# Transposing y by DMA instead of by TensorE in pass 2 of a linear-attention block

## The chip, the cores and the metric

The kernel runs on one Trainium2 chip, as one program on all 8 cores. Each core takes one of the 8 sequences of the batch, 8192 tokens of 1024 features, and the cores exchange nothing. The time of a run is that of its slowest core, in device microseconds (us).

## The reference

```
xn  = layernorm(x)                                   # per token, 1024 features
q, k, v = xn@Wq+bq, xn@Wk+bk, xn@Wv+bv               # 16 heads of 64
q' = exp(q @ wq_feat);  k' = exp(k @ wk_feat)        # 256 features a head
context = sum over tokens of k'^T v;  k_sum = sum over tokens of k'
y   = (q' @ context) / (q' . k_sum + 1e-6)
out = x + y @ Wproj + bproj + xn @ (W + C V_r^T)^T + b
```

Sums over tokens run over all 8192 tokens of a sequence, so no y exists before every k' and v of the sequence has been made. The low-rank part C V_r^T is folded into W once, on the chip.

## The kernel before, in words

A tile is 512 tokens; there are 16 (`NT`). Each tile's 1024 features are handled in 8 parts (`p`) of 128, which is two heads. Pass 1 normalises a tile, stores it to a scratch tensor in HBM, transposes it by DMA (line 194, from the SBUF tensor `tok` into `xnT`, 128 tokens a time), and makes k, v, k' and the context sums. In pass 1's last tile the q groups of tiles 0 and 1 are made.

Pass 2 is the loop over `u` at the end of `blk.tensor`; one turn of it is called a slot here. It has 137 slots. In slot u TensorE runs, in this order: the q group of part (u-1)%8 of the tile two ahead (line 305, 8 matmuls of 512 columns, slots 1 to 112), the first half of an output group (`o_ffn`, line 315, 8 matmuls, for part number u-9), four transposes of y for part number u-2 (`y_trans`, line 419), the second half of the output group (`o_proj`, line 327, 8 matmuls against `yT`), the numerators and denominators of part number u-1 (`num`, line 407, 16 matmuls of 65 columns), and the q features of part number u (`q_feats`, line 392, 4 matmuls). Slots 0 to 8 have no output group, slots 129 to 136 have little else.

VectorE follows in its own written order: in slot u it divides (`y_div`, lines 633 to 647) and writes y token-major into `tok`, evicts q (`q_out`, line 624), copies the transposed y out of PSUM bank `pF[:, 0]` to `yT` (`yt_copy`, line 660), and evicts the output group into one of three buffers `osb` (`o_out`, line 670). ScalarE takes the four exponentials of a slot (line 779) out of the four banks `pF`, the first of which the transposes also use.

SyncE's queue issues, in a written order, the store of each output group (line 217), and once a tile the reload of a normalised tile from HBM, transposed on its way (`reload`, line 207). An instruction of this queue that has to wait holds back all that stands behind it. GpSimd issues the load of x for the residual, 2 MB a tile (line 265); tile s+2's waits for the last `o_out` of tile s.

`g_q` and `g_o` number the groups that share the two banks `pM`; a group waits for the eviction of the one two before it. `yT` and `xnT` are rings of two and five tiles.

Of the kernel before, what the change touches and what calls it, by code (L numbers as in the profile page):

```python
# [8 lines left out]
BF16 = mybir.dt.bfloat16  # L9
# [3 lines left out]
D = 1024  # L13
NTOK = 8192
NT = 16
T = 512
NP = 8
# [5 lines left out]


QLAST = 8 * (NT - 2)


def g_k(t, p):
# [3 lines left out]
def g_v(t, i):  # L32
    return 16 * (t - 1) + 2 * i + 1


def g_q(n, p):
    if n < 2:
        return 16 * 15 + 2 * p + n
    k = 8 * (n - 2) + p
    return 16 * 16 + k + max(k - 8, 0)  # L40


def g_o(s, p):
    j = 8 * s + p
    return 16 * 16 + min(j + 9, QLAST) + j


def build_nc():
# [17 lines left out]
    with es:  # L66
# [3 lines left out]
        def sem(name):  # L70
            return es.enter_context(nc.semaphore(name))
# [12 lines left out]
        xnT = [t[:] for t in xnT_] + [VX[:, 0:8 * T].rearrange("p (c t) -> p c t", c=8)]  # L84

        tokn = [tok[:], W3[:, 0:4, :]] + [tok[:]] * (NT - 2)
        yT = [W2[:, 4 * i:4 * i + 4, :].rearrange("p a (b t) -> p (a b) t", t=T) for i in range(2)]
        kt = [sb(f"kt{i}", [128, 8, T], BF16) for i in range(2)]
        fp = [sb(f"fp{i}", [128, 4, T], BF16) for i in range(2)]
# [20 lines left out]
        pM = es.enter_context(nc.psum_tensor("pM", [128, 2, T], F32))  # L110
        pF = es.enter_context(nc.psum_tensor("pF", [128, 4, T], F32))
        pC = es.enter_context(nc.psum_tensor("pC", [128, 2, T], F32))
        pT = pF[:, 0, :].bitcast(BF16)

        kbank = [pC[:, 0, :], pC[:, 1, :], pF[:, 2, :], pF[:, 3, :], pM[:, 0, :], pM[:, 1, :], pF[:, 0, :], pF[:, 1, :]]
        vbank = [pM[:, 0, :], pM[:, 1, :], pF[:, 0, :], pF[:, 1, :], pF[:, 2, :], pF[:, 3, :], pC[:, 0, :], pC[:, 1, :]]
# [46 lines left out]
        den_done = sem("den_done")  # L163
        rden_done = sem("rden_done")
        y_out = sem("y_out")
        tr_mm = sem("tr_mm")
        yt_out = sem("yt_out")
        blk = es.enter_context(nc.Block())

        def rows(d, s):  # L170
# [5 lines left out]
        @blk.sync  # L176
        def _(sp):
            for c in range(8):
                sp.dma_start(xt[c // 4][:, c % 4, :], d_x[128 * c:128 * (c + 1), :]).then_inc(x_first[c], 16)
            sp.dma_start(cst128[:], d_cst128).then_inc(c128_in, 16)  # L180
            sp.wait_ge(wk_in[7], 16)
            sp.dma_start(bvb[:], d_bv.partition_broadcast(128)).then_inc(bvb_in, 16)
            sp.wait_ge(wv_in[7], 16)
            for c in range(8):
                sp.wait_ge(xn_ready, c + 1)
                sp.dma_start(d_xn[128 * c:128 * (c + 1), :], tokn[c // 4][:, c % 4, :]).then_inc(xn_st[c // 4], 16)
            for n in range(2, NT):
                if n == 4:
                    sp.wait_ge(v0_mm, 8)
                elif n > 4:  # L190
                    sp.wait_ge(main_mm, g_v(n - 4, 7) + 1)
                for tc in range(4):
                    sp.wait_ge(xn_ready, 4 * n + tc + 1)
                    sp.dma_start_transpose(xnT[n % 4][:, :, 128 * tc:128 * (tc + 1)],
                                           tok[:, tc, :]).then_inc(xt_in[n % 4], 16)
                    sp.dma_start(d_xn[T * n + 128 * tc:T * n + 128 * (tc + 1), :],
                                 tok[:, tc, :]).then_inc(xn_st[n % 2], 16)

            def reload(n):
                sp.wait_ge(xn_st[n % 2], 64 * (n // 2 + 1))  # L200
                if n < 4:
                    sp.wait_ge(main_mm, g_v(n + 12, 7) + 1)
                elif n == 4:
                    sp.wait_ge(ctx_mm, 8 * NT)
                else:
                    sp.wait_ge(main_mm, g_o(n - 5, 7) + 1)
                sp.dma_start_transpose(xnT[n % 5], d_xn[T * n:T * (n + 1), :]).then_inc(xq_in[n % 5], 16)  # L207

            for n in range(5):
                reload(n)  # L210
            k = 0
            for s in range(NT):
                if s + 4 >= 5 and s + 4 < NT:
                    reload(s + 4)
                for p in range(NP):
                    sp.wait_ge(main_out, g_o(s, p) + 1)
                    sp.dma_start(d_outT[128 * p:128 * (p + 1), T * s:T * (s + 1)],
                                 osb[:, k % 3, :]).then_inc(out_st[k % 3], 16)
                    k += 1
            for i in range(3):  # L220
                sp.wait_ge(out_st[i], 16 * ((8 * NT - i + 2) // 3))

# [45 lines left out]
        def _(te):  # L268
# [49 lines left out]
            def o_proj(s, p):  # L318
                g = g_o(s, p)
                if g == g_o(0, 0):  # L320
                    te.wait_ge(wpj_in, 128)
                for hc in range(8):
                    if p == 0 and hc == 0:
                        te.wait_ge(yt_out, 8 * s + 7)
                    if p == 0 and hc == 7:
                        te.wait_ge(yt_out, 8 * s + 8)
                    mm = te.matmul(bank(g), W1[:, hc, 128 * p:128 * (p + 1)], yT[s % 2][:, hc, :],  # L327
                                   start=False, stop=(hc == 7))
                mm.then_inc(main_mm, 1)
# [51 lines left out]
            def q_feats(s, p):  # L381
                u = 8 * s + p
                if u == 0:
                    te.wait_ge(kexp_done, 4 * 8 * NT)
                else:
                    te.wait_ge(qexp_done, 4 * u)
                if u >= 2:
                    te.wait_ge(yt_out, u - 1)
                te.wait_ge(main_out, g_q(s, p) + 1)
                for fc in range(2):  # L390
                    for hh in range(2):
                        te.matmul(pF[:, 2 * hh + fc, :], wqf[64 * hh:64 * (hh + 1), 128 * fc:128 * (fc + 1)],  # L392
                                  kt[s % 2][64 * hh:64 * (hh + 1), p, :],
                                  start=True, stop=True).then_inc(qfeat_mm, 1)

            def num(u):
# [12 lines left out]
                                           ctxF[:, p, 65 * (2 * hh + fc):65 * (2 * hh + fc + 1)],  # L409
                                           start=(fc == 0), stop=(fc == 1))  # L410
                mm.then_inc(num_mm, 1)

            def y_trans(u):
                p = u % 8
                te.wait_ge(y_out, u + 1)
                if u + 1 < 8 * NT:
                    te.wait_ge(qexp_done, 4 * (u + 1) + 1)
                for tc in range(4):
                    tr = te.transpose(pT[:, 128 * tc:128 * (tc + 1)], tok[:, tc, 128 * p:128 * (p + 1)], idn)  # L419
                tr.then_inc(tr_mm, 1)  # L420

            def first_trans(c):
                te.wait_ge(xn_ready, c + 1)
# [36 lines left out]
            for t in range(1, NT + 1):  # L460
                for p in range(NP):
# [9 lines left out]
                    if u >= 1:  # L471
                        ctx(u - 1)
                    k_feats(t - 1, p)
            for u in range(8 * NT + 9):
                if 1 <= u <= QLAST:
                    q_group((u - 1) // 8 + 2, (u - 1) % 8)
                if u >= 9:
                    o_ffn((u - 9) // 8, (u - 9) % 8)
                if 2 <= u < 8 * NT + 2:
                    y_trans(u - 2)  # L480
                if u >= 9:
                    o_proj((u - 9) // 8, (u - 9) % 8)
                if u == 0:
                    ctx(8 * NT - 1)
                elif u <= 8 * NT:
                    num(u - 1)
                if u < 8 * NT:
                    q_feats(u // 8, u % 8)

        @blk.vector  # L490
        def _(ve):
# [135 lines left out]
            def y_div(u):  # L627
# [9 lines left out]
                    ve.wait_ge(y_out, u)  # L637
                ve.reciprocal(rden[:], den[:]).then_inc(rden_done, 1)  # L638
                ve.wait_ge(rden_done, u + 1)
                if u >= 8:  # L640
                    ve.wait_ge(tr_mm, u - 7)
                elif u == 0:
                    ve.wait_ge(xt_in[(NT - 1) % 4], 64 * ((NT - 3) // 4 + 1))
                    ve.wait_ge(xn_st[(NT - 1) % 2], 64 * 8)
                for b in range(2):
                    rd = rden[:, 4 * b:4 * (b + 1)].rearrange("p (r x) -> p r x", x=1).to_broadcast([128, 4, 64])
                    mul = ve.tensor_mul(tok[:, 2 * b:2 * b + 2, 128 * p:128 * (p + 1)].rearrange(  # L647
                        "p t (h x) -> p t h x", h=2),
                        units[:, b, :, 0:64].rearrange("p (t h) x -> p t h x", t=2),
                        rd.rearrange("p (t h) x -> p t h x", t=2))  # L650
                mul.then_inc(y_out, 1)

            def yt_copy(u):
                s, p = u // 8, u % 8
                ve.wait_ge(tr_mm, u + 1)
                if s >= 2:
                    ve.wait_ge(main_mm, g_o(s - 2, 7) + 1)
                elif u == 0:
                    ve.wait_ge(main_mm, g_v(NT - 1, 7) + 1)
                ve.tensor_copy(yT[s % 2][:, p, :], pT[:, 0:T]).then_inc(yt_out, 1)  # L660

            def o_out(s, p):
                g = g_o(s, p)
# [26 lines left out]
            for t in range(1, NT + 1):  # L690
                for p in range(NP):
# [9 lines left out]
                        ctx_add(u - 1)  # L701
                    if 9 <= u < 73:
                        fold_add(u - 9)
            for u in range(8 * NT + 9):
                if u == 0:
                    ctx_add(8 * NT - 1)
                if 2 <= u < 8 * NT + 2:
                    y_div(u - 2)
                if 1 <= u <= QLAST:
                    q_out((u - 1) // 8 + 2, (u - 1) % 8)  # L710
                if 2 <= u < 8 * NT + 2:
                    yt_copy(u - 2)
                if u >= 9:
                    o_out((u - 9) // 8, (u - 9) % 8)

        @blk.scalar
        def _(ac):
# [111 lines left out]
```

## Time and profile before

| | |
|---|---|
| three runs | 1486.58, 1486.59, 1655.68 us, median 1486.59 |
| profiled execution, its own time | 1480.9 us |
| its span, slowest core (core 1) | 1479.3 us |
| spans of the 8 cores | 1474.8 to 1479.3 us |
| mean granted TensorE clock of the cores | 0.997 to 0.999 of full speed |
| TensorE busy, matmuls | 1443.7 us, 98% |
| VectorE busy | 740.5 us, 50% |
| ScalarE busy | 550.1 us, 37% |
| share of the 16 DMA engines, queue 1 (SyncE) and 0 (GpSimd) | 26.5% and 21.5% |

The span is the time between the first and the last instruction of a core; the execution's own time is 1.6 us more. The profile was taken on a quicker execution than the timed ones, by 5.7 us. All rows below are of core 1. Busy times of TensorE count each matmul from its start to its modelled end, and these overlap, so what an instruction costs there is better read from the starts in the chain that ended last.

### The profile page before, as it was taken

Reading aid. Unit: us, or ns where it says so; the run is one execution under the profiler, and the core shown is the slowest. Engines: PE = TensorE matmul, PEld = TensorE weight load, DVE = VectorE, ACT = ScalarE, POOL = GpSimd, SP = SyncE. Lnnn points to the kernel's source line nnn. Section 1 sums busy time; section 2 is a strip of 40 time slices with the busy share of each in tenths; the row PEclk is TensorE's granted clock in tenths of the full one; section 3 lists DMA queues with packets and bytes.
Section 4 is the critical chain, followed back from the end, with each engine's and each line's share of the span. In section 5 each row is a group of like instructions: output and inputs, shape, how many; then the busy total and the mean of one; then the engine's idle time right before and its main releaser. Section 6 shows DMA issues by size and latency. Waiting matters only on the chain.

```text
span 1479.3 us, 32136 instructions; the slowest of 8 cores (1474.8 to 1479.3 us)
## 1 busy us (share of the span) xinstructions
PE 1443.7 (98%) x11392; PEld 732.4 (50%) x11392; DVE 740.5 (50%) x1622; ACT 550.1 (37%) x1082; POOL 53.6 (4%) x84
## 2 busy tenths in 40 slices
PE   4999999999999999998999999999999999999999
PEld 2455555555555555444444444444444444444554
DVE  5466666666655553335444444444444444444442
ACT  2344444444444444444233233332333323323440
POOL 4000000000100000100000000000000000000000
PEclk9999999999999999999999999999999999999999
DMA  9947445544844434590076337347426624631331
GB/s 187 262 118 191 126 128 129 129 129 122 171 115 115 115 67 78 67 163 16 36 129 97 90 107 120 67 107 122 99 68 128 129 60 106 129 94 44 108 115 71
DMA packets 176441, 164.78 MB, mean 111 GB/s; under 512 B 129824, under 2 KB 129952, under 8 KB 176288
## 3 DMA queue, kind: packets, MB, share of 16 engines
q1 hardware_dynamic: 154272, 86.55, 26.5%
q0 software_dynamic: 22016, 76.19, 21.5%
q8 instruction: 97, 1.59, 0.4%
q14 instruction: 56, 0.46, 0.1%
HBM read 90.00 MB, written 50.33 MB: 95 GB/s over the span
## 4 chain that ended last, share of the span: by engine, by line
PE 94%; DMA 2%; issue 1%; SPq 1%; DVE 1%; ACT 1%; DVEq 0%; ACTq 0%; POOLq 0%
PE pM L305 15%; PE pM L282 15%; PE pM L315 14%; PE pM L327 14%; PE pM L294 14%; PE pF L343 5%; PE pF L392 5%; PE pC L367 4%; PE pC L407 4%; PE pF L419 2%; DMA outT<-osb 1%; DMA xt<-x 1%; SPq L207 1%; PE pF L439 1%; PE pF L455 0%
## 5 line engine op out<-in xcount | busy, mean ns | idle before, releaser
L779 ACT ACTIVATE fp<-pF 128x512 bf16<-128x512 f32 x512 | 264.4, 604 | 527.2 <-PE pF L392 527.2
L768 ACT ACTIVATE fp<-pF 128x512 bf16<-128x512 f32 x512 | 264.4, 604 | 304.0 <-PE pF L343 304.0
L327 PE MATMUL pM<-W 128*128 128x512 bf16 x1024 | 241.9, 379 | 0.0
L282 PE MATMUL pM<-xnT,W 128*128 128x512 bf16 x960 | 228.0, 380 | 0.3 <-DVE kt L586 0.3
L294 PE MATMUL pM<-W,xnT 128*128 128x512 bf16 x960 | 226.8, 379 | 0.0
L305 PE MATMUL pM<-xnT,W 128*128 128x512 bf16 x832 | 198.5, 383 | 0.0
L315 PE MATMUL pM<-xnT,W 128*128 128x512 bf16 x832 | 196.6, 379 | 0.0
L670 DVE SCALAR_TENSOR_TENSOR osb<-pM,bsum,xt 128x512 f32<-128x512 f32 x128 | 96.1, 751 | 182.3 <-PE pM L327 175.8
L586 DVE TENSOR_SCALAR kt<-pM,cst_sb 128x512 bf16<-128x512 f32 x120 | 90.1, 751 | 175.0 <-PE pM L282 174.9
L624 DVE TENSOR_SCALAR kt<-pM,cst_sb 128x512 bf16<-128x512 f32 x128 | 96.1, 751 | 116.7 <-PE pM L305 98.3
L294 PEld LDWEIGHTS pM<-W,xnT 128*128 128x128 bf16 x960 | 94.0, 98 | 113.2 <-issue 0.3
L327 PEld LDWEIGHTS pM<-W 128*128 128x128 bf16 x1024 | 95.1, 98 | 92.2
L282 PEld LDWEIGHTS pM<-xnT,W 128*128 128x128 bf16 x960 | 84.2, 98 | 110.7 <-issue 25.4
L305 PEld LDWEIGHTS pM<-xnT,W 128*128 128x128 bf16 x832 | 74.1, 98 | 116.9 <-issue 42.6
L315 PEld LDWEIGHTS pM<-xnT,W 128*128 128x128 bf16 x832 | 80.7, 98 | 99.4 <-issue 3.4
L660 DVE COPY W<-pF 128x512 bf16<-128x512 bf16 x128 | 54.3, 424 | 138.0 <-PE pF L419 138.0
L647 DVE TENSOR_TENSOR tok<-pC,rden 128x256 bf16<-128x256 f32 x256 | 96.8, 419 | 22.2 <-DVE rden L638 21.5
L595 DVE TENSOR_TENSOR VX<-pM,bvb 128x512 bf16<-128x512 f32 x120 | 82.3, 685 | 40.3 <-PE pM L294 37.0
L407 PEld LDWEIGHTS pC<-ctxF,fp 128*128 128x128 bf16 x2048 | 81.8, 98 | 30.7 <-issue 2.1
L367 PEld LDWEIGHTS pC<-VX,fp 128*128 128x128 bf16 x2048 | 79.7, 98 | 33.1 <-issue 3.4
L407 PE MATMUL pC<-ctxF,fp 128*128 128x65 bf16 x2048 | 86.2, 194 | 1.1 <-ACT fp L779 0.4
L367 PE MATMUL pC<-VX,fp 128*128 128x65 bf16 x2048 | 83.5, 194 | 2.7 <-ACT fp L768 2.7
(80 smaller groups left out, 852.3 us busy)
## 6 DMA issues: line engine op xcount, KB each, us to landing
xt<-xT POOLq DMA_DIRECT2D x16, 2048.0 KB, 17.3
outT<-osb SPq DMA_DIRECT2D x128, 256.0 KB, 2.1
xt<-x POOLq DMA_DIRECT2D x14, 2048.0 KB, 8.6
xn_scratch<-tok SPq DMA_DIRECT2D x60, 256.0 KB, 3.3
xt<-x SPq DMA_DIRECT2D x8, 512.0 KB, 10.7
osb<-wffnT POOLq DMA_DIRECT2D x16, 256.0 KB, 4.2
W<-wk POOLq DMA_DIRECT2D x8, 256.0 KB, 9.6
W<-wv POOLq DMA_DIRECT2D x8, 256.0 KB, 20.9
```

Source lines behind the costliest of these rows:

```text
L282: mm = te.matmul(bank(g), W1[:, dc, 128 * p:128 * (p + 1)], xnT[t % 4][:, dc, :], start=(dc == 0), stop=(dc == 7))
L294: mm = te.matmul(bank(g), xnT[t % 4][:, dc, 128 * tc:128 * (tc + 1)], W2[:, dc, 512 * half:512 * (half + 1)], start=(dc == 0), stop=(dc == 7))
L305: mm = te.matmul(bank(g), W3[:, dc, 128 * p:128 * (p + 1)], xnT[n % 5][:, dc, :], start=(dc == 0), stop=(dc == 7))
L315: te.matmul(bank(g), W4[:, dc, 128 * p:128 * (p + 1)], xnT[s % 5][:, dc, :], start=(dc == 0), stop=False)
L327: mm = te.matmul(bank(g), W1[:, hc, 128 * p:128 * (p + 1)], yT[s % 2][:, hc, :], start=False, stop=(hc == 7))
L367: mm = te.matmul(pC[:, u % 2, 65 * r:65 * (r + 1)], fp[u % 2][:, 2 * hh + tc // 2, FD * (tc % 2) + 128 * fc:FD * (tc % 2) + 128 * (fc + 1) ...
L407: mm = te.matmul(pC[:, tc // 2, 65 * r:65 * (r + 1)], fp[u % 2][:, 2 * hh + fc, 128 * tc:128 * (tc + 1)], ctxF[:, p, 65 * (2 * hh + fc):65 ...
L624: ve.tensor_scalar(kt[n % 2][:, p, :], pM[:, g % 2, :], bq[:, p:p + 1], None, ALU.add).then_inc(main_out, 1)
L647: mul = ve.tensor_mul(tok[:, 2 * b:2 * b + 2, 128 * p:128 * (p + 1)].rearrange("p t (h x) -> p t h x", h=2), units[:, b, :, 0:64].rearrang ...
L670: ve.scalar_tensor_tensor(osb[:, k % 3, :], pM[:, g % 2, :], bsum[:, p:p + 1], xr[s % 2][:, p, :], ALU.add, ALU.add).then_inc(main_out, 1)
L768: ac.activation(fp[u % 2][:, korder[k], :], pF[:, korder[k], :], AF.Exp).then_inc(kexp_done, 1)
L779: ac.activation(fp[u % 2][:, qorder[k], :], pF[:, qorder[k], :], AF.Exp).then_inc(qexp_done, 1)
```

## The change

TensorE no longer transposes y, and VectorE no longer copies it. Instead SyncE issues, for each half of a tile (4 of its 8 parts), four DMA transposes of 128 tokens by 512 features each, from token-major y in SBUF to `yT` in SBUF, each half with semaphores of its own. That is 128 DMA transposes in pass 2. Token-major y now has two tiles (`tok`, and a piece of `VX` that pass 1 no longer needs). Output groups run 12 slots behind instead of 9 (`LAG`), so pass 2 has 140 slots, and the two halves of an output group on TensorE follow each other with nothing between. The wait of the q features for `yt_copy` is gone.

```diff
+LAG = 12
 def g_q(n, p):
-    return 16 * 16 + k + max(k - 8, 0)
+    return 16 * 16 + k + max(k + 1 - LAG, 0)
 def g_o(s, p):
-    return 16 * 16 + min(j + 9, QLAST) + j
+    return 16 * 16 + min(j + LAG, QLAST) + j
+        ytok = [tok[:], VX[:, 4160:4160 + 4 * D].rearrange("p (c d) -> p c d", c=4)]
-        pT = pF[:, 0, :].bitcast(BF16)
...
+            def y_trans(s, half):                       # SyncE
+                sp.wait_ge(y_out, 8 * s + 4 * half + 4)
+                if s < 2 and half == 0:
+                    sp.wait_ge(main_mm, g_v(NT - 1, 7) + 1)
+                elif half == 0:
+                    sp.wait_ge(main_mm, g_o(s - 2, 7) + 1)
+                for tc in range(4):
+                    sp.dma_start_transpose(yT[s % 2][:, 4 * half:4 * half + 4, 128 * tc:128 * (tc + 1)],
+                                           ytok[s % 2][:, tc, 512 * half:512 * (half + 1)]
+                                           ).then_inc(yt_in[s % 2][half], 16)
+            for u in range(8 * NT + LAG):
+                if u % 8 == 5 and u < 8 * NT:
+                    y_trans(u // 8, 0)
+                if u % 8 == 1 and u >= 9 and u < 8 * NT + 8:
+                    y_trans(u // 8 - 1, 1)
+                if u >= LAG:
+                    k = u - LAG
+                    s, p = k // 8, k % 8
+                    if p == 0 and 1 <= s and s + 4 < NT:
+                        reload(s + 4)
                     sp.wait_ge(main_out, g_o(s, p) + 1)
                     sp.dma_start(d_outT[...], osb[:, k % 3, :]).then_inc(out_st[k % 3], 16)
...
 # TensorE, o_proj
-                    if p == 0 and hc == 0:
-                        te.wait_ge(yt_out, 8 * s + 7)
-                    if p == 0 and hc == 7:
-                        te.wait_ge(yt_out, 8 * s + 8)
+                    if p == 0 and hc % 4 == 0:
+                        te.wait_ge(yt_in[s % 2][hc // 4], 64 * (s // 2 + 1))
 # q_feats
-                if u >= 2:
-                    te.wait_ge(yt_out, u - 1)
-            def y_trans(u):
-                te.wait_ge(y_out, u + 1)
-                if u + 1 < 8 * NT:
-                    te.wait_ge(qexp_done, 4 * (u + 1) + 1)
-                for tc in range(4):
-                    tr = te.transpose(pT[:, 128 * tc:128 * (tc + 1)], tok[:, tc, 128 * p:128 * (p + 1)], idn)
 # the loop of pass 2
-                if u >= 9:
-                    o_ffn((u - 9) // 8, (u - 9) % 8)
-                if 2 <= u < 8 * NT + 2:
-                    y_trans(u - 2)
-                if u >= 9:
-                    o_proj((u - 9) // 8, (u - 9) % 8)
+                if u >= LAG:
+                    o_ffn((u - LAG) // 8, (u - LAG) % 8)
+                    o_proj((u - LAG) // 8, (u - LAG) % 8)
...
 # VectorE, y_div
-                if u >= 8:
-                    ve.wait_ge(tr_mm, u - 7)
+                if p == 0 and s >= 2:
+                    ve.wait_ge(yt_in[s % 2][0], 64 * (s // 2))
+                    ve.wait_ge(yt_in[s % 2][1], 64 * (s // 2))
-            def yt_copy(u):
-                ve.tensor_copy(yT[s % 2][:, p, :], pT[:, 0:T]).then_inc(yt_out, 1)
```

## Rows read from the trace of the kernel before

**Rows 1.** The page: TensorE's busy time, and the granted clock in 40 slices.

```profile
PE 1443.7 (98%) x11392; PEld 732.4 (50%) x11392; DVE 740.5 (50%) x1622; ACT 550.1 (37%) x1082; POOL 53.6 (4%) x84
...
PEclk9999999999999999999999999999999999999999
```

**Rows 2.** The chain that ended last, full slots: start us, us, what.

```profile
693.95 1.83 PE pM L305 x8
...
697.51 0.22 PE pF L419 x4
697.73 1.73 PE pM L327 x8
699.46 0.51 PE pC L407 x16
699.97 0.54 PE pF L392 x4
...
752.97 1.83 PE pM L305 x8
```

**Rows 3.** Groups by line and shape: busy us, mean ns, then idle before.

```profile
L419 PE MATMUL pF<-cstb_sb,tok 128*128 128x128 bf16 x512 | 49.5, 219 | 0.2 <-DVE tok L647 0.2
```

**Rows 4.** The chain in pass 1, one matmul of 128 columns between others.

```profile
218.26 0.06 PE pC L377
```

**Rows 5.** The chain at the start of pass 2: ends of slots 1 and 8.

```profile
659.68 1.85 PE pM L305 x8
...
687.40 1.83 PE pM L305 x8
```

**Rows 6.** Timeline of slots 1 and 2: start us, us, engine, what.

```profile
658.47 0.67 PE L407 MATMUL pC<-ctxF,fp 128*128 128x65 bf16 x16
...
659.08 0.60 PE L392 MATMUL pF<-kt,cstb_sb 64*128 64x512 bf16 x4
...
659.56 2.07 ACT L779 ACTIVATE fp<-pF 128x512 bf16<-128x512 f32 x4 [1.83 <-PE pF L392]
...
661.88 0.67 PE L407 MATMUL pC<-ctxF,fp 128*128 128x65 bf16 x16
...
663.03 0.61 PE L392 MATMUL pF<-kt,cstb_sb 64*128 64x512 bf16 x4 [0.48 <-DVE W L660]
```

**Rows 7.** The chain in slots 128 and 129.

```profile
1445.51 1.74 PE pM L327 x8
...
1448.78 0.77 DVE tok L647 x2
...
1449.68 0.38 PE pF L419 x4
1450.07 1.73 PE pM L327 x8
```

**Rows 8.** SyncE's DMA transposes in pass 1, SBUF to SBUF, 128x1024: ns held, landing.

```profile
L194 SPq DMA_TRANSPOSE xnT<-tok x56: 1216/1316/2525, 78.6 to 549.2; - x56
...
DMA to landing us min/median/max: 3.0/3.7/6.0
```

**Rows 9.** SyncE's reloads from 700 us on: ns held min/median/max, and landing.

```profile
L207 SPq DMA_TRANSPOSE xnT<-xn_scratch x9: 11277/17577/20338, 740.6 to 1266.4; - x9
...
DMA to landing us min/median/max: 15.0/19.9/26.2
```

**Rows 10.** SyncE's reloads of the whole run into the first four tiles.

```profile
L207 SPq DMA_TRANSPOSE xnT<-xn_scratch x13: 4328/17450/37166, 551.3 to 1266.4; - x13
```

**Rows 11.** The chain around one reload: eviction, reload held, store's landing.

```profile
896.36 0.76 DVE osb L670
...
897.67 11.28 SPq L207
...
909.04 16.66 DMA outT<-osb
```

**Rows 12.** Who waited for whom: us in total, times, longest us.

```profile
DVE osb L670 <- DMA outT<-osb: 6.5, 2, 4.5
...
PE pM L315 <- DVE osb L670: 1.4, 1, 1.4
```

More of the change, by code:

```diff
@@ L165, in build_nc @@
         y_out = sem("y_out")
-        tr_mm = sem("tr_mm")
-        yt_out = sem("yt_out")
+        yt_in = [[sem(f"yt_in{i}{j}") for j in range(2)] for i in range(2)]
         blk = es.enter_context(nc.Block())
@@ L210, in _ @@
                 reload(n)
[L211 to L215, printed above, removed]
+            def y_trans(s, half):
[18 more added lines that the diff above has]
+                        reload(s + 4)
                     sp.wait_ge(main_out, g_o(s, p) + 1)
@@ L218, in _ @@
                                  osb[:, k % 3, :]).then_inc(out_st[k % 3], 16)
-                    k += 1
             for i in range(3):
@@ L411, in num @@
                 mm.then_inc(num_mm, 1)
-            def y_trans(u):
-                p = u % 8
-                te.wait_ge(y_out, u + 1)
-                if u + 1 < 8 * NT:
-                    te.wait_ge(qexp_done, 4 * (u + 1) + 1)
-                for tc in range(4):
-                    tr = te.transpose(pT[:, 128 * tc:128 * (tc + 1)], tok[:, tc, 128 * p:128 * (p + 1)], idn)
-                tr.then_inc(tr_mm, 1)
             def first_trans(c):
@@ L473, in _ @@
                     k_feats(t - 1, p)
-            for u in range(8 * NT + 9):
+            for u in range(8 * NT + LAG):
                 if 1 <= u <= QLAST:
                     q_group((u - 1) // 8 + 2, (u - 1) % 8)
-                if u >= 9:
-                    o_ffn((u - 9) // 8, (u - 9) % 8)
-                if 2 <= u < 8 * NT + 2:
-                    y_trans(u - 2)
-                if u >= 9:
-                    o_proj((u - 9) // 8, (u - 9) % 8)
+                if u >= LAG:
+                    o_ffn((u - LAG) // 8, (u - LAG) % 8)
+                    o_proj((u - LAG) // 8, (u - LAG) % 8)
                 if u == 0:
@@ L639, in y_div @@
                 ve.wait_ge(rden_done, u + 1)
-                if u >= 8:
-                    ve.wait_ge(tr_mm, u - 7)
+                s = u // 8
+                if p == 0 and s >= 2:
+                    ve.wait_ge(yt_in[s % 2][0], 64 * (s // 2))
+                    ve.wait_ge(yt_in[s % 2][1], 64 * (s // 2))
                 elif u == 0:
@@ L646, in y_div @@
                     rd = rden[:, 4 * b:4 * (b + 1)].rearrange("p (r x) -> p r x", x=1).to_broadcast([128, 4, 64])
-                    mul = ve.tensor_mul(tok[:, 2 * b:2 * b + 2, 128 * p:128 * (p + 1)].rearrange(
+                    mul = ve.tensor_mul(ytok[s % 2][:, 2 * b:2 * b + 2, 128 * p:128 * (p + 1)].rearrange(
                         "p t (h x) -> p t h x", h=2),
@@ L651, in y_div @@
                 mul.then_inc(y_out, 1)
-            def yt_copy(u):
[L654 to L659, printed above, removed]
-                ve.tensor_copy(yT[s % 2][:, p, :], pT[:, 0:T]).then_inc(yt_out, 1)
             def o_out(s, p):
@@ L703, in _ @@
                         fold_add(u - 9)
-            for u in range(8 * NT + 9):
+            for u in range(8 * NT + LAG):
                 if u == 0:
@@ L710, in _ @@
                     q_out((u - 1) // 8 + 2, (u - 1) % 8)
[L711 to L714, printed above, removed]
+                if u >= LAG:
+                    o_out((u - LAG) // 8, (u - LAG) % 8)
         @blk.scalar
```

## The prediction

> **What bounds the kernel now.** I read the page first. TensorE is busy 98% of the span and its granted clock stands at nine tenths or more in every slice, that is at its upper level of 2.4 GHz; VectorE is at 50% [rows 1]. So work that leaves TensorE shortens the kernel, and work that leaves VectorE does nothing unless TensorE waits for it. The second view is the chain that ended last in pass 2. Nine full slots run from 693.95 to 752.97, 6.56 us each, with no wait in them, and each is a sum of TensorE pieces: q 1.83, first half of the output group 1.73, transposes 0.22, second half 1.73, numerators 0.51, features 0.54 [rows 2]. The third is the start of pass 2, where a slot has no output group. Seven slots from 659.68 to 687.40 take 3.96 each [rows 5], though their TensorE work is only 1.83 + 0.22 + 0.51 + 0.54 = 3.10: the timeline shows that the features wait for VectorE's copy of the transposed y [rows 6]. Last come the waits, where pass 2 shows little: VectorE waited twice for a store's landing, 6.5 us, and 1.4 us of it reached TensorE [rows 12].
>
> **What is removed: 512 transposes.** Their busy time is 49.5 us [rows 3]. That isn't what they cost, because each is counted to the end of its drain, which the next matmul overlaps. In the chain four of them take 0.22 us, 0.056 each [rows 2], and a single 128-column matmul in pass 1 takes 0.06 there [rows 4]. I take 0.222 us a slot; 49.5/128 = 0.39 is the upper end. In slots 12 to 112 that gives 101 x 0.222 = 22.4 us, in slots 113 to 127 15 x 0.222 = 3.3, in slot 128 0.2.
>
> The Trainium skill, "VectorE: DVE Perf Modes", section "The three transpose paths", puts a 128x128 bf16 transpose at 390 ns on TensorE; by that the 512 would cost 200 us, an estimate from that page. The chain's 0.056 us decides against it for a stream of them.
>
> In slot 129 the last part's transposes stand alone. Output half one ends at 1447.25 + 0.51 + 1.73 = 1449.49; then TensorE waits until 1449.68 and transposes 0.38 until 1450.07 [rows 7]. Removed: 0.6.
>
> **The start.** Without the copy a short slot is bound by ScalarE's loop: features start to first exponential 0.48 (659.08 to 659.56), four exponentials 2.07 (to 661.63), numerators start 0.25 later (661.88), next features 0.61 after that (658.47 to 659.08): 3.41 us [rows 6]. Bounds are 2.88, the TensorE work alone, and today's 3.96. Slots 2 to 8 now take 27.7 and slots 9 to 11 3 x 6.56 = 19.7, together 47.4. After the change slots 2 to 11 are all short, 10 x 3.41 = 34.1, and three output groups of 2 x 1.73 move to the end, 10.4: 44.5. Saved 2.9, between 8 and -3 by the bounds. VectorE's copies, 128 of them, are worth nothing beyond this; elsewhere TensorE's own work covers them.
>
> **Sum on TensorE:** 22.4 + 3.3 + 0.2 + 0.6 + 2.9 = 29.4 us.
>
> **What is added: 128 DMA transposes on SyncE's queue.** The nearest rows are pass 1's, SBUF to SBUF, twice as wide: they hold the queue 1.3 us each (1.2 to 2.5) and land 3.7 us after issue (3.0 to 6.0) [rows 8]. Upper end: a reload moves twice the bytes of a half tile and was held up to 37.2 us [rows 10], so a half tile might be held 18.6. The lower end is half of 1.3 each, 2.6 for four. I take 4 x 1.3 = 5.3 us with gaps, since this row is the same kind between the same memories. The new waits themselves are met early: on SyncE the wait for y stands ahead of the store of the same slot, and VectorE's division comes ahead of that store's eviction; VectorE's new wait before it overwrites token-major y is for transposes issued nine slots before. Three places must bear the DMAs.
>
> First, TensorE's wait for half one. y of the last part is written 2.3 us after the output group's end (1447.25 to 1449.55 [rows 7]). Counted from the same point, the fifth matmul of the second half of the group that needs it comes after 0.51 + 0.54 + 3 x 6.33 + 1.83 + 1.73 + 0.86 = 24.5 us. The last of the four transposes lands at 2.3 + 3 x 1.35 + 3.7 = 10.1. Covered, with 14 us to spare. At the end of the program the slots are shorter: 0.51 + 3 x 3.45 + 1.73 + 0.86 = 13.5 against 10.1, still covered by 3.4; with four holds of 2.5 it would be late by about 1.
>
> Second, reloads. They were issued 8 slots ahead of need, and will be 5 slots ahead, 5 x 6.33 = 31.7 us. The longest landing since 700 us was 26.2 [rows 9]. Covered, by 5.
>
> Third, the stores, queued behind both. Only three `osb` buffers exist. The first store after a reload (A) must have landed when VectorE wants its buffer, four slots after the last eviction before the reload: 896.36 + 4 x 6.56 = 922.6, which is reload + 24.9; it landed at 925.7, and 1.4 us reached TensorE [rows 11, 12]. With slots of 6.33 it is wanted at reload + 24.0, so such a case costs 0.9 more, on one or two of 11 reloads. TensorE has about 2 us of slack behind VectorE here (0.51 + 0.54 + 1.83 less the 0.75 of an eviction). The second store (B) is now behind the next tile's first four transposes: median hold 17.6, + 0.4, + 5.3, + 2.1 for its landing (stores land in 2.0 at best, longer beside a reload) = 25.4 after the reload. It is wanted at 24.0 + 6.3 = 30.3, and TensorE feels it from 32.3. The longest hold, 20.3, with four transposes of 2.5 gives 33: about 1 us late. So A and B may add 0 to 3 us on a core; I take 1.5.
>
> Total: 29.4 - 1.5 = 27.9 us. The profiled execution is 1480.9 with a span of 1479.3; its span should become 1451.4. The timed median is 5.7 us above the profiled execution, and I assume that this stays: 1486.6 - 27.9 = 1458.7 us, 1.9% less.
>
> **Rivals.**
>
> A, the forecast: transposes for nearly nothing, 1455 to 1463. For it: pass 1 has the same kind of DMA, as many bytes a tile, held 1.3 us and landed in 3.7 [rows 8]. Chance 0.54.
>
> B, the queue gives part of it back. Four transposes behind a reload are issued while the residual load of 2 MB is still moving, and hold SyncE at the long end, 10 us or more; then store B is late by 1 to 2 us on most of the 11 reloads, and A with it. 11 x 1.5 = 16 us: 1475 (1464 to 1482). For it: the reload itself is held 11 to 20 us there [rows 9] and only 4.3 where least [rows 10]. Against: by its end the congestion is mostly over. Chance 0.22.
>
> C, more is gained than the sum: short slots nearer their 2.88 and the present 1.4 us of waiting gone; 29.4 + 1.4 + up to 5 gives 1451 to 1455. Against: the ScalarE loop has no slack. Chance 0.12.
>
> D, slower. The four transposes behind a reload hold SyncE for Y us, and store B reaches TensorE late by 17.6 + 0.4 + Y + 2.1 - 32.3 = Y - 12.2, eleven times. The gain is eaten when that is 2.7 us, Y = 14.9 (3.7 each, 1.5 times the longest of pass 1), and it is over 2% slower from Y = 17.6. At the upper end, Y = 18.6, 11 x 6.4 = 70 us: 1486.6 - 29.4 + 70 = 1527 us.  For it: only that reload row of 37.2. Chance 0.09.
>
> The same page gives 1309 ns for a 128x128 transpose by DMA, and advises TensorE where PSUM will do. Sixteen blocks one after another would be 20.9 us a half tile, so this rule is rival D, at an estimated 1553 us. The trace speaks against it: eight blocks landed in 3.7 us, 0.46 each [rows 8].
>
> E, the change doesn't take effect as it says: the transposes land late at every tile for a reason that no row shows, or TensorE slows while a DMA writes `yT`; the gain is nil, 1487. Nothing speaks for it but that pass 2 hasn't had such a DMA yet. Chance 0.03.
>
> **How the numbers follow.** The prediction is A's. The range takes in C's middle and most of B: 1452 to 1478 leaves out D, E, the upper edge of B and the lower of C, some 0.2. A measurement of this kernel can tell about 2% from no change, and 2% less is 1456.9, inside A's range. About a half of A and nearly all of C lie apart from the rest there: faster by over 2% is 0.12 + 0.25 = 0.37; within 2% the rest of A, all of B and E, 0.54; slower 0.09.
>
> **What the next profile would show.** Full slots of 6.33 us in the chain, the two output halves 1.73 + 1.73 with nothing between. Short slots of 3.4, now ten, with the releaser ScalarE. Line 305 to 392 busy sums unchanged. The new transposes held 0.7 to 2.5 us each on SyncE. The waits of VectorE for stores a little above 6.5 us. The prediction is wrong if TensorE waits for `yT` or a reload at all, if line 670's waits for stores reach tens of us, if the short slots stay near 3.9, or if the removed transposes give back 0.39 a slot and not 0.22.

## The result, and the profile after

| | before | after |
|---|---|---|
| timed runs, median | 1491.95 us (4) | 1462.89 us (4; 1459.11 to 1469.69) |
| ratio to before | | 0.984, 95% interval 0.981 to 0.987 |
| the same kernel again, later | 1484.61 us (7) | 1462.11 us (4), 0.985, 0.9835 to 0.9865 |
| median of the eight cores' spans in the profiled execution | 1476.5 us | 1450.4 us |
| slowest core's span there | 1479.3 us | 1467.4 us |

The first median of before includes a disturbed run of 1655.68 us; the ratios leave such runs out. The kernel is 1.6% faster; 1.9% was forecast, and 1458.7 us stands against 1462.9. Two numbers have to be kept apart here, because the time is that of the slowest core. The first view is the span and mean granted clock of each core after the change (three of the eight; the others lie between 1448.4 and 1450.7):

```profile
core 0: 1467.4 us, clock 0.991
core 1: 1448.9 us, clock 0.998
...
core 6: 1455.3 us, clock 0.996
```

Core 1, on which the prediction worked, went from 1479.3 to 1448.9 us; 1451.4 was forecast. Cores 0 and 6 lie above the rest, and more than any did in the profile before, where the eight spans lay within 4.5 us.

A single profile carries an error of some us, and the record has the cores' spans of the timed executions too. Over those of the second session the median core took 1478.7 us before (7 executions) and 1451.9 after (4), and the slowest core lay 4.3 us above it before and 7.9 after. In two other sessions the median core of before took 1479.3 and 1478.2. So the profile of before, with its 1476.5, is of an execution that was quick by about 2 us.

The chain that ended last shows the middle of core 1's pass 2 (start us, us, what). It answers to [rows 2]; that both start at 693.95 is chance:

```profile
693.95 1.83 PE pM L321 x8
695.78 1.73 PE pM L331 x8
697.51 1.73 PE pM L341 x8
699.23 0.51 PE pC L419 x16
699.75 0.54 PE pF L404 x4
700.28 1.83 PE pM L321 x8
```

A full slot is 6.33 us (693.95 to 700.28) where it was 6.56. Lines 331 and 341, the two halves of an output group, follow each other, and the 0.22 us between them is gone.

The chain in the last of the short slots, which answers to [rows 6]:

```profile
690.01 0.58 PE pF L404 x4
...
690.92 1.58 ACT fp L770 x3
692.50 0.24 issue
692.74 0.67 PE pC L419 x16
693.41 0.54 PE pF L404 x4
```

Features to features is 3.40 us (690.01 to 693.41), and the chain goes through ScalarE's exponentials, no longer through a copy by VectorE.

SyncE's new transposes on core 1 (ns that one holds the queue, min/median/max, then first and last start; below them, us from issue to landing), beside [rows 8]:

```profile
L219 SPq DMA_TRANSPOSE W<-tok x64: 1174/1238/2257, 671.0 to 1377.0; - x64
L219 SPq DMA_TRANSPOSE W<-VX x64: 1174/1237/6428, 701.6 to 1413.1; - x64
...
DMA to landing us min/median/max: 2.3/2.5/17.0
```

TensorE waited for none of them on any core. What did grow are the waits for stores. From the waits of core 1, then of core 6 (us in total, times, longest), beside [rows 12]:

```profile
DVE osb L663 <- DMA outT<-osb: 8.0, 2, 5.0
...
PE pM L331 <- DVE osb L663: 0.5, 1, 0.5
```

```profile
DVE osb L663 <- DMA outT<-osb: 22.0, 4, 7.6
...
PE pM L331 <- DVE osb L663: 5.9, 3, 3.3
```

Over the eight cores VectorE's waits for stores average 5.3 us before, 13.7 after, and 19.5 in the profile of the repetition. Not all of that is the stores' lateness. Where no store is late, VectorE waits at the same place for TensorE, and longer after the change, since it no longer copies y in between. The first line is core 1's timeline before, the second after (start us, us, engine and what, then the wait and what ended it):

```profile
778.33 0.75 DVE L670 SCALAR_TENSOR_TENSOR osb<-pM,bsum,xt 128x512 f32<-128x512 f32 x1 [1.30 <-PE pM L327]
779.92 0.75 DVE L663 SCALAR_TENSOR_TENSOR osb<-pM,bsum,xt 128x512 f32<-128x512 f32 x1 [2.70 <-PE pM L341]
```

A wait for a late store holds these 1.3 or 2.7 us as well. Without them the 17 waits of before leave 2.5 us a core, the 23 after 6.0, and the 35 of the repetition 7.7.

Core 0 has one stall that belongs to none of this. It is in its waits, and in the busy time by stretch (us of the stretch, PE busy, PEld, DVE, ACT, POOL, then granted clock, DMA share, GB/s):

```profile
PE pC L419 <- issue: 13.2, 1, 13.2
```

```profile
655.00:660.00 5.00, 1.78 (x7) 0.60 (x5) 0.75 (x1) 0.62 (x2) 0.00 (x0) 0.84 1.25 46
660.00:665.00 5.00, 0.00 (x0) 0.00 (x0) 0.00 (x0) 0.00 (x0) 0.00 (x0) 0.50 1.31 50
665.00:670.00 5.00, 0.00 (x0) 0.00 (x0) 0.00 (x0) 0.00 (x0) 0.00 (x0) 0.50 1.41 69
670.00:675.00 5.00, 4.98 (x45) 2.56 (x47) 1.60 (x5) 2.06 (x4) 0.00 (x0) 0.70 0.70 158
```

No engine computes from 660 to 670 us, in slot 1, while the DMA engines are fully busy (the view's shares pass 1 here) and move 50 GB/s. The granted clock went from its upper level, 2.4 GHz, to half of it while TensorE idled. Shorter stalls put down to nothing stood a little earlier, in pass 1's last tile, before the change too: 2.4 us on core 1, at 624 us.

### The profile page after: what moved, and what is told of

Its sections match the earlier page's. It is cut to its first block, busy times and chain, and to the rows that moved or that the text cites. A ratio compares the mean times of both kernels' runs of the same rounds, so it can differ in the third digit from the quotient of the medians.

```text
span 1467.4 us, 30446 instructions; the slowest of 8 cores (1448.4 to 1467.4 us)
## 1 busy us (share of the span) xinstructions
PE 1419.5 (97%) x10880; PEld 704.0 (48%) x10880; DVE 687.6 (47%) x1494; ACT 550.1 (37%) x1082; POOL 53.5 (4%) x84
## 4 chain that ended last, share of the span: by engine, by line
PE 93%; DMA 2%; SPq 2%; issue 2%; ACT 1%; DVE 1%; ACTq 0%; DVEq 0%; POOLq 0%
PE pM L331 15%; PE pM L298 15%; PE pM L341 15%; PE pM L321 14%; PE pM L310 14%; PE pF L357 5%; PE pF L404 5%; PE pC L419 4%; PE pC L381 4%; SPq L208 1%; ACT fp L770 1%; DMA xt<-x 1%; DMA outT<-osb 1%; PE pF L442 1%; PE pF L458 0%
## 5 line engine op out<-in xcount | busy, mean ns | idle before, releaser
L341 PEld LDWEIGHTS pM<-W 128*128 128x128 bf16 x1024 | 100.4, 98 | 121.4 <-issue 1.1
L298 PEld LDWEIGHTS pM<-xnT,W 128*128 128x128 bf16 x960 | 84.2, 98 | 110.7 <-issue 25.4
L419 PE MATMUL pC<-ctxF,fp 128*128 128x65 bf16 x2048 | 86.7, 194 | 16.8 <-issue 13.2
L500 DVE BATCH_NORM_STATS2 bst<-xt 128x6 f32<-128x512 f32 x128 | 81.3, 679 | 5.0 <-DMA xt<-x 5.0
L404 PE MATMUL pF<-kt,cstb_sb 64*128 64x512 bf16 x512 | 78.3, 385 | 0.0
```

Of the source, the lines that this page charges most:

```text
L298: mm = te.matmul(bank(g), W1[:, dc, 128 * p:128 * (p + 1)], xnT[t % 4][:, dc, :], start=(dc == 0), stop=(dc == 7))
L419: mm = te.matmul(pC[:, tc // 2, 65 * r:65 * (r + 1)], fp[u % 2][:, 2 * hh + fc, 128 * tc:128 * (tc + 1)], ctxF[:, p, 65 * (2 * hh + fc):65 ...
```

## The experiments

Spans below are medians of the eight cores in the profiled execution, unless the slowest is named. Compare them with 1476.5 before, and with 1450.4 and 1451.2 in the two profiles after. Where it matters, the same median over all executions that the ratio rests on stands beside them; it is 1479.3, 1478.7 and 1478.2 for the kernel before in three sessions, and 1450.1 and 1451.9 for the changed one in two.

**The lag alone.** The kernel before, 12 slots of lag, three tiles of `yT`; the transposes stay on TensorE.

```diff
-    return 16 * 16 + min(j + 9, QLAST) + j
+    return 16 * 16 + min(j + LAG, QLAST) + j            # LAG = 12, the loops too
...
+        yT += [VX[:, 4160:4160 + 8 * T].rearrange("p (c t) -> p c t", c=8)]
```

> The kernel before with the output groups 12 slots behind instead of 9, and a third tile of transposed y so that this is possible; TensorE still transposes y and VectorE still copies it. My theory (the transposes' own 0.222 us a slot is the gain): full slots stay at 6.56 us, ten short slots of 3.96 take the place of seven and three full ones, so the span rises by 10 x 3.96 + 10.4 - 47.4 = 2.6 us; the median of the eight cores' spans goes from 1476.5 to about 1479, the time within 1% of before. Rival (the later start of the output groups is what helps): a median span near 1455, and full slots under 6.5 us.

Measured: 0.9997 of before, 0.9965 to 1.0029; median span 1482.2. The lag brings nothing. Its chain on core 3, with line 307 the q group and 317 the first output half:

```profile
696.83 1.85 PE pM L307 x8
700.78 1.83 PE pM L307 x8
702.61 1.73 PE pM L317 x8
...
707.34 1.83 PE pM L307 x8
```

Short slots are 3.95 us and full ones 6.56, as before. The span rose by 5.7 between the two profiles where 2.6 was expected, but that surplus is chance: over nine executions the median core took 1482.2, against 1479.3 before in the same session, 2.9 more.

**Four idle transposes a slot.** The changed kernel, with TensorE's work put back and nothing else.

```diff
+            def idle_trans(u):
+                if u + 1 < 8 * NT:
+                    te.wait_ge(qexp_done, 4 * (u + 1) + 1)
+                for tc in range(4):
+                    te.transpose(pT[:, 128 * tc:128 * (tc + 1)], idn, idn)
...
                     o_ffn((u - LAG) // 8, (u - LAG) % 8)
+                if 2 <= u < 8 * NT + 2:
+                    idle_trans(u - 2)
```

> The changed kernel with four 128-column transposes a slot put back on TensorE between the two halves of the output group, of a constant into the PSUM bank that they used before; nobody reads them and VectorE copies nothing. My theory: 0.222 us in each of the 117 slots that TensorE bounds, nothing in the short slots, which ScalarE's loop bounds at 3.40: +26 us, the median of the cores' spans from 1450.3 to about 1476. Rival 1 (an instruction costs its busy time, 0.39 us a slot of four): +46 us, 1496. Rival 2 (the gain came from the waits for the copy, not from the transposes): under +5 us, 1455 or less.

Measured: 0.999 of before, 0.996 to 1.002; median span 1480.3, +30 and +29 against the two profiles after. Over ten executions the median core took 1477.6, +28 and +26 against the executions after, where +26 was expected. The whole gain is gone. The chain on core 3 (line 322 the q group, 332 and 342 the output halves, 430 the idle transposes):

```profile
689.35 1.83 PE pM L322 x8
691.18 0.22 PE pF L430 x4
...
692.75 1.83 PE pM L322 x8
...
702.71 1.83 PE pM L322 x8
704.54 1.73 PE pM L332 x8
706.27 0.22 PE pF L430 x4
706.50 1.73 PE pM L342 x8
...
709.27 1.83 PE pM L322 x8
```

In a full slot they cost 0.22 (702.71 to 709.27 is 6.56). In a short slot they cost nothing: 3.40 (689.35 to 692.75), with four transposes in it. So TensorE's work doesn't bound those slots, and the chain there runs through ScalarE's exponentials. Neither rival's size fits: not the +46 of the busy times, nor under +5.

**Twice the DMA transposes.** Each set of four is issued first into a spare buffer, then as before.

```diff
+                for tc in range(4):
+                    sp.dma_start_transpose(dup[:, :, 128 * tc:128 * (tc + 1)],
+                                           ytok[s % 2][:, tc, 512 * half:512 * (half + 1)]
+                                           ).then_inc(dup_in, 16)
```

> The changed kernel in which each set of four DMA transposes is issued twice, first into a spare buffer, so that both SyncE's time and the bytes of these transposes double. My theory (the DMA transposes are nearly free because everything behind them has slack): each set holds SyncE 10 us instead of 5; the second store after a reload is late in some tiles, the waits of VectorE for stores rise from the 4 to 22 us of a core to 20 to 60, of which TensorE feels up to 10; the median span goes from 1450.3 to 1451 to 1460. Rival (the queue is already the limit, as in my case D): each added us of hold is paid, 11 tiles x 5 us, 1500 or more.

Measured: 0.989 of before, 0.981 to 0.997; median span 1462.5, +12. VectorE's waits for stores are 33 to 73 us a core, TensorE's behind them 1.9 to 14.8. From the waits of core 7:

```profile
DVE osb L671 <- DMA outT<-osb: 73.1, 15, 7.0
...
PE pM L349 <- DMA W<-VX: 1.3, 1, 1.3
```

The mechanism is the expected one. Its size is 2.5 us beyond the expected band for the span, and the waits go beyond their bands too (60 for VectorE, 10 for TensorE); TensorE also waits 0.4 to 1.6 us a core for transposed y. The rival's 55 us didn't come. So the store path had slack for the first set and little for the second.

**A lag of 10.**

```diff
-LAG = 12
+LAG = 10
```

> The changed kernel with the output groups 10 slots behind instead of 12. My theory: two short slots fewer, each 3.40 us long for 2.88 us of TensorE work, -1.0 us; the half tile lands 9 to 10 us after the end of the output group against 11.8 in full slots, so no wait there; at the end of the program it is needed at 6.6 and lands at 9, +2 to 3 us once; together within 2 us of the changed kernel's median span of 1450.3. Rival (the transposes need the 12 slots): TensorE waits for the transposed y at every tile, 1 us or more each, 1465 or more.

Measured in a single execution: median span 1460.2, about +10. From the waits of core 5:

```profile
PE pM L341 <- DMA W<-VX: 5.8, 2, 3.1
...
PE pM L341 <- DMA W<-tok: 3.2, 2, 2.9
```

My expectation missed, and so did the rival. TensorE waits for transposed y in four tiles, not at the end alone and not in all: near 696 us in the first tile, where slots are short, and near 1355, 1397 and 1436 us, where slots have no q group and take 4.6 us. In full slots nothing waits. I had worked out only full slots and the last tile. One effect is the other way round: VectorE's waits for stores are 0 to 4.5 us a core here, since the next tile's transposes no longer stand in the turn after a reload.

**The first two residual loads later.**

```diff
             for s in range(NT):
+                if s < 2:
+                    gp.wait_ge(qexp_done, 4 + 32 * s)
```

> The changed kernel in which the first two residual loads (2 MB each) are issued 40 and 70 us later: the first when pass 2's first exponentials are done, the second 8 slots after it, instead of both as soon as pass 1 no longer needs the buffers, beside the first reloads and the load of the last weights. Theory (TensorE's stalls of 2.6 to 13.2 us that the trace puts down to nothing, around the first slots of pass 2, are DMA congestion there): these stalls vanish on all cores, and the slowest core comes within 6 us of the median one. Rival (they come from the five reloads alone): cores with stalls of 2 us or more at that place remain, about 3 of 8.

Measured: 0.985 of before, 0.983 to 0.988, no change. No core has a stall of 1 us or more put down to nothing, but every core waits for transposed y once, in tile 0. From the waits of core 4:

```profile
PE pM L343 <- DMA W<-tok: 3.1, 1, 3.1
```

The second load now started at 684.6 us, just as tile 0's second set of transposes was in flight, and these landed 9.4 us later in the chain. The slowest core lies 12.8 us above the median one, where under 6 was expected, with store waits of up to 23.5 us in VectorE and 9.9 in TensorE behind them. The move took one congestion away and made another. That the stalls are absent from one profile is weak evidence, since four to six of the eight cores had none of over 1 us in the profiles before and after as well.

**Residual loads away from the reloads.**

```diff
-                    gp.wait_ge(main_out, g_o(s - 2, 7) + 1)
+                    gp.wait_ge(main_out, g_o(s - 1, 2) + 1)
```

> The changed kernel in which each later residual load waits for three more output groups, so that it no longer starts together with a reload. Theory (the reload and the stores behind it are late because two queues share the DMA engines there): the reloads hold SyncE 4 to 6 us instead of 14 and land in 7, VectorE's waits for stores fall from 4 to 22 us a core to under 2, TensorE's from up to 5.9 to 0; median span 1450.3 to about 1449, the slowest core 2 to 5 less. Rival (the reload is slow by itself): its hold stays above 12 us and the waits stay.

Measured: 0.980 of before, 0.978 to 0.982; median span 1447.1, slowest 1450.7. No core has any wait for a store. SyncE's reloads on core 4 from 730 us on (ns held, and us to landing), beside [rows 9]:

```profile
L208 SPq DMA_TRANSPOSE xnT<-xn_scratch x9: 3929/4104/5133, 742.6 to 1249.0; - x9
...
DMA to landing us min/median/max: 6.0/6.3/7.6
```

Residual loads gain as well: 2 MB land in 10.0 us on core 1 (median), against 15.5 in the changed kernel.

**Five output buffers.**

```diff
+        obuf = [osb[:, i, :] for i in range(3)] + [bvb[:, 0:T], bvb[:, T:2 * T]]
...
-                                 osb[:, k % 3, :]).then_inc(out_st[k % 3], 16)
+                                 obuf[k % 5]).then_inc(out_st[k % 5], 16)
```

> The changed kernel with five output buffers instead of three, nothing else moved. Theory (the store waits are all that the queue costs): VectorE's waits for stores go to 0 though holds and landings stay, median span 1450.3 to about 1449. Rival (what is late in these tiles is something else as well, the reload or the transposed y): TensorE then waits for one of them instead, and the span stays.

Measured: 0.980 of before, 0.976 to 0.984; median span 1446.3, slowest 1449.1. No wait for a store on any core, though on core 1 the reloads are held as long as ever:

```profile
L209 SPq DMA_TRANSPOSE xnT<-xn_scratch x9: 12552/17338/21907, 745.9 to 1252.6; - x9
...
DMA to landing us min/median/max: 20.4/21.4/26.2
```

Its interval just reaches the changed kernel's. Two independent ways to end the same wait give the same time: over three executions each the median core took 1447.1 with residual loads moved and 1446.7 here, 4.8 and 5.2 less than the 1451.9 of the changed kernel. The store waits were what the change left on the table, and no second wait stood behind them.

**The changed kernel again.**

> The changed kernel once more, unaltered, on the chip of the three others: median of the cores' spans 1450, time 0.984 of before within 0.003.

Measured: 0.985, 0.9835 to 0.9865; median span 1451.2. Core 4, which had the most store waits, shows how they arise. Its SyncE queue around one reload (start us, us held):

```profile
793.90 20.55 SPq L208 DMA_TRANSPOSE xnT<-xn_scratch  x1
814.54 0.53 SPq L234 DMA_DIRECT2D outT<-osb  x1
815.23 9.47 SPq L219 DMA_TRANSPOSE W<-VX  x4
824.80 7.93 SPq L234 DMA_DIRECT2D outT<-osb  x4
```

And its chain there:

```profile
814.54 9.95 DMA outT<-osb
824.58 0.76 DVE osb L663
```

The first store (A) is issued 20.6 us after the reload and lands 30.6 after it; four transposes then hold the queue 9.5 us, and the next store (B) is issued at 824.8. VectorE waited 9.4 us for A. Of its ten waits on this core seven are for A and end 24 to 31 us after a reload began, and three are for B and end 31 to 32 us after it. Over all cores A ended 29 of the 35 waits here (137 of 156 us), and in the first profile after 19 of 23 (96 of 110 us).

**All three measures together**, the second load now after the first output group:

```diff
+                if s == 0:
+                    gp.wait_ge(qexp_done, 4)
+                if s == 1:
+                    gp.wait_ge(main_out, g_o(0, 0) + 1)
```

> The changed kernel with five output buffers, residual loads that start three output groups after a reload, and the first two residual loads moved out of the crowded start, the second of them now only after the first output group, so that it can't meet tile 0's transposes as it did before. Theory: no store waits, no unexplained TensorE stalls of 1 us or more at the start of pass 2, no wait for transposed y; all cores within 4 us of 1446, time 0.975 to 0.979 of before. Rival (the two moves only shift the congestion, as the second load did when it was moved alone): TensorE waits for a DMA somewhere on most cores, 0.98 or more.

Measured: 1452.53 us, 0.977 of before, 0.973 to 0.981; spans 1445.4 to 1450.7, the last just beyond the 4 us about 1446 that were expected. This version beats both kernels, though its interval overlaps those of the two single measures. No store waits and no wait for y, but cores 1, 2 and 4 again have stalls of 2.0 to 3.5 us put down to nothing, at 624 to 639 us, where none of over 1 was expected; the first residual load is issued at 657 to 660 us there. So these don't come from the residual loads.

**The same move in the kernel before.**

> The kernel before with the residual loads three output groups later, as in the changed kernel's version. Theory (the store waits were small before the change and were mostly made by it): VectorE's waits for stores, 1.6 to 9.4 us a core, vanish, the median span falls by 0 to 1 us, the time is 0.996 to 1.000 of before; so of the 0.5% that this move gives the changed kernel most is the change's own cost. Rival (residual load against reload costs both kernels alike): 0.995 or less here too.

Measured: 0.9965 of before, 0.9943 to 0.9986; median span 1476.5, as before, and no store waits. That the median span didn't move is an effect of the quick profile before: over twelve and seventeen executions of one session the median core went from 1478.2 to 1476.3, 1.9 less where 0 to 1 was expected, and the slowest from 1485.2 to 1480.3. My expectation's band holds the ratio, but the conclusion written with it doesn't follow: the move gives the changed kernel 0.980 against 0.985, 8 us, and the kernel before 0.9965 against 1, 5 us, so half or more of it was there to be had before. The rival isn't excluded, with an interval that reaches 0.9943.

## Why the prediction was nearly right, and where it missed

**What bounds the kernel: shown.** Putting 0.22 us a slot of idle transposes back on TensorE takes the whole gain away; the lag alone brings none.

**The price of a transpose, 0.222 us a slot and not 0.39: shown**, by the chain after (6.33) and by the idle transposes (6.56 again, +26 to +28 us in all over the executions, not +46). A transpose by TensorE costs 0.056 us in this chain. By 390 ns apiece (the Trainium skill, "VectorE: DVE Perf Modes", "The three transpose paths") four would have been 1.56 us a slot, by an estimate from that table; that doesn't hold here.

**The start, 3.41 us a short slot: shown**, 3.40 measured.

**The sum, 29.4 us: shown where nothing else waits.** With residual loads moved away in both kernels, the median span goes from 1476.5 to 1447.1 between the profiles, and from 1476.3 to 1447.1 over the executions, 29.2. The two were measured in different sessions and on different chips, and medians of single executions differ by 2 to 4 us, so that it agrees to a few tenths is luck; that it agrees within a us or two isn't.

**The DMA transposes' own price: shown.** Held 1.24 us (1.3 taken), landed in 2.5 (3.7 taken); no wait for y, and none for a reload. The longest hold of one, 6.4 us, lies outside the 0.7 to 2.5 that the prediction looked for.

**The step that failed is the size of the store term, 1.5 us.** On the median core the stores cost the changed kernel about 5 us (1451.9 against 1447.1 and 1446.7 without their waits) and the kernel before 1.9 (1478.2 against 1476.3), so the change added some 3 there, and the median core got 26.8 us (1478.7 to 1451.9) of its 29.4. On unlucky cores it was more, and unlucky cores set the time. A core's wait for stores reached 46 us in one profile, TensorE's share 7; "tens of us" there was the prediction's own sign of being wrong.

Three things went into that. First, A, the store right behind a reload. I had it 0.9 us dearer, on one or two tiles, and looked more closely at B, the next one; but A made most of the waits. The eight cores of an execution have 88 such reloads. The median time from one to A's landing hardly moved: 21.5 us before, 21.0 and 22.4 after. What grew is the tail: A landed more than 26.9 us after the reload 2 times before, and 7 times in either profile after, with a longest of 30.5 against 28.8. Second, the four transposes behind a reload. 5.3 us was taken and the median is 6.0, but they took 9 us or more after 26 of 176 reloads, and 16.3 behind one held only 6.8 (core 1, 905 us), so the reload's traffic isn't over when its hold ends. Third, I read the spread of core 1 alone.

My reason for A, that shorter slots want it earlier, doesn't carry the growth. With idle transposes, where slots are 6.56 again, A landed later than that 11 times, and TensorE's waits behind late evictions, summed over the eight cores, are 30 us, against 21 and 23 in the two profiles after and 3 before. What makes the tail, though A stands ahead of the new transposes in the queue, stays open. That they share the DMA engines with A is only argued. For it: with the same lag and no DMA transposes the tail has 2 of 88, and with a lag of 10, where they are issued three turns after a reload and not one, none (longest 25.4). Against it: with five buffers it has 1 of 88, though the transposes stand right behind A there too.

Rival B named the path, transposes and late stores behind a reload, but had them at 10 us or more and late in most tiles, B before A, and at 1475 us put it too high.

**The assumption that the 5.7 us between timed and profiled executions stays** was never more than that, and it was luck that it did so little harm. The profiled execution after was the slowest of its four, so a profile may lie on either side; and the slowest core's distance from the median one grew from 4.3 to 7.9 us. The timed median fell by 23.7 us against the three runs known at the time (1486.6), 4.2 less than forecast.

**Rival D didn't come.** TensorE felt no such delay in most tiles. Its condition was that a set of four ends 32.9 us after the reload ahead of it began (17.6 + 0.4 + 14.9), on most of 11 tiles; the latest on any core, in both profiles after, ended 31.4 us after it. Sets of 14.9 us and more did come, up to 19.7, but only in one tile and behind reloads held 5 to 7 us. The Trainium skill, "VectorE: DVE Perf Modes", "The three transpose paths", has 1309 ns for a 128x128 transpose by DMA. By an estimate from that, the four blocks in one of these DMAs take 5.2 us; they landed in 2.5 us here, a fixed part included.

**Left open:** the 13.2 us stall of core 0 and its small relatives. They fall where the DMA engines are fullest. Delaying the first residual loads left none on eight cores in one profile and three in another. What TensorE lacked in that time was not shown. One candidate that nobody tested is the loading of instructions through the same DMA engines: on core 0 a packet of an instruction queue, 16 KB, moved at 662.5 us, inside the stall; but inside core 1's 2.4 us before the change there was none.

## What to carry to other kernels

Price an instruction on the bounding engine by what the chain loses without it, not by its busy time, and check the price by putting idle copies back. When work moves to a DMA queue, its landing was easy to cover here; what cost time was what it delayed behind it, so give the stores more buffers, or keep two big transfers of different queues from starting together. And forecast the slowest of eight cores, not the one in the profile: read the same wait on all eight, in more than one execution, and take out of a wait what the engine would have waited anyway.

## What the runs showed of the hardware

A DMA transpose from SBUF to SBUF of 128x512 holds SyncE 1.24 us, and one of 128x1024 1.3 [rows 8]: the hold hardly depends on the bytes. By these numbers fewer, wider ones would nearly halve SyncE's time; that was not tried.

A transposing reload of 1 MB beside a 2 MB load from another queue is held 17 us and lands in 21 (core 1 with five buffers); by itself it is held 4.1 and lands in 6.3 (core 4 with residual loads moved), while the 2 MB take 10.0 instead of 15.5. Run one after the other, the two need 16 us; together, 21. The Trainium skill, "Advanced Engine Details and Errata", "X-Bar Transpose (TRN2)", says that transposing DMAs are as fast as others. These runs show less: by itself this one moves 1 MB in 6.3 us, 166 GB/s, and the plain load by itself 2 MB in 10.0, 210 GB/s, with fixed parts in both; and a transpose of 128 KB from SBUF to SBUF lands in 2.5 us, where a plain store of 256 KB takes 2.0 to 2.2 at the median. In the worst stretch, beside others, the engines moved 50 GB/s at full share.

A TensorE that idled for 13 us came back at half its granted clock: 0.50 while it waited, 0.70 over the next 5 us. An idle stretch of 2 us just before, at the turn of the two passes (650 to 652 us), was followed by a fall too: 0.52 over 654 to 656 us on the same core.
